# Feed-forward attention in a decoder kernel: the first group's queries in a bank of their own, the high part of its keys on VectorE, and the last group's high part behind the first exponentials

## The chip, the cores and the metric

The kernel runs on all 8 cores of one Trainium2 chip. Each core computes 128 of the 1024 rows of the output (4 sequences of 256 tokens; a pair of cores shares a sequence) and nothing is exchanged between cores. The metric is the device time of the slowest core in microseconds.

## What is computed

A decoder layer of three blocks with a norm behind each: causal self-attention with rotary positions (8 heads of 128), cross-attention to a context of 512 tokens (16 heads of 64, scores clipped), and a feed-forward block. The edit lies in the attention at the head of that last block:

```python
nx = _layernorm(x, ln1_w, ln1_b)
qkv = nx @ Wqkv + bqkv                       # 16 heads of 8
scores = jnp.einsum('bqhd,bkhd->bhqk', q, k) / jnp.sqrt(jnp.float32(HEAD_DIM))
scores = jnp.where(causal, scores, jnp.finfo(scores.dtype).min)
attn = jax.nn.softmax(scores, axis=-1)
out = jnp.einsum('bhqk,bkhd->bqhd', attn, v).reshape(B, S, D)
x = x + out @ Wo + bo
# then norm, gate with top 2 of 8 experts, all experts computed, final norm
```

Everything is float32.

## The kernel before

The order of each engine's instructions is written out by hand, one block per engine, and the engines are tied by named semaphores. There is no loop over tiles in the part that matters: each core has 128 queries and 256 keys, and the 16 heads of 8 values are worked on in four groups of four heads.

How a group is prepared: a head has only 8 values, but TensorE takes 32 partitions per row group. So the host repeats each head's weight columns four times, and the four copies carry the high and the low part of a split of the float32 value: TensorE writes queries (128 columns) and keys (256 columns) of group g into one PSUM bank (`group`, L666 to L672; `QK_BANK` = 0, 1, 2, 7). ScalarE forms the high part `f_hi` in the rounded type float32r, times a 0/1 pattern per partition, so that copies which shall stay whole get zero (`high`, L900 to L907, two instructions: queries, keys). VectorE subtracts it from the product plus bias and so writes the stack `f_st` (`stack`, L1071 to L1079, two instructions). The one product of 32 stacked rows then gives scores of full precision in one pass.

The groups are prepared in the order 0, 2, 1, 3 (`QK_ORDER`, L352); `stacked(g)` is a group's place in it, plus 1. Semaphore `f_QK` counts the groups that TensorE has written, `f_hid` ScalarE's high parts (two per group), `f_std` the finished stacks.

Then, per group and pair p of its heads: `group_scores` (L674, banks 3 to 6, one per head), `group_max` on VectorE (L1081, mask and row maximum, one custom instruction and one read of its accumulator per head), `group_exp` on ScalarE (L909, exponential with row sum), `group_probs` (L684, transposes on TensorE), `group_copy` on ScalarE or VectorE, and `group_outputs` (L694). The values of the block (`values`, L1095) come in between.

The order on each engine around the change:

- TensorE (L706 to L721): the four `group`s, scores (0,0) and (0,1), the value product once two stacks are done, four products on zeros that keep the clock up, scores (1,0), transposes (0,0), then a wait for the stack of group 3, one such product, scores (1,1), transposes (0,1), and so on.
- ScalarE (L924 to L931): four times `high`, then exponentials (0,0), (0,1), (1,0), copy, exponentials (1,1).
- VectorE (L1103 to L1111): stack 0, stack 2, maxima (0,0), stack 1, maxima (0,1), stack 3, maxima (1,0), values, maxima (1,1).

Behind the attention come its output product, a norm (L1128 to L1132), the gate and the eight experts, whose weights were loaded during the cross-attention.

Of the kernel before, what the change touches and what calls it, by code (L numbers as in the profile page):

```python
# [22 lines left out]
F32 = mybir.dt.float32  # L23
# [3 lines left out]
ALU = mybir.AluOpType  # L27
ACT = mybir.ActivationFunctionType
# [3 lines left out]
P = 128  # L32
# [10 lines left out]
FG = FH // 4  # L43
# [9 lines left out]
C_ID, C_MASK, C_IOTA, C_LOW = 0, P, 3 * P, 3 * P + E  # L53
# [22 lines left out]
def wait(eng, sem, n):  # L76

    if n > 0:
        eng.wait_ge(sem, n)
# [8 lines left out]
def build_program(nc, a, out):  # L88
    with ExitStack() as ctx:
        build(nc, ctx, a, out)  # L90


def build(nc, ctx, a, out):
    def sb(name, shape, dt=F32):
        return ctx.enter_context(nc.sbuf_tensor(name, shape, dt))

    def sem(name):
        return ctx.enter_context(nc.semaphore(name))

    def sems(text):  # L100
        return [sem(n) for n in text.split()]

    PS = ctx.enter_context(nc.psum_tensor("PS", [P, 8, 512], F32))

    def bank(i):
        return PS[:, i, :]
# [7 lines left out]
    def keep_clock(pe, n, o):  # L114

        for _ in range(n):
            pe.matmul(o, idle[:, 0:P], idle[:], start=True, stop=True)  # L117
# [3 lines left out]
    const = sb("const", [P, N_CONST])  # L121
    ident = const[:, C_ID:C_ID + P]
    vec = sb("vec", [P, N_VEC])
    qk_bias = sb("qk_bias", [P, 2, FG])
    low_bias = sb("low_bias", [P, 2, FG])
# [49 lines left out]
    f_wqk = sb("f_wqk", [P, 2 * FG * P])  # L175
    f_wv = sb("f_wv", [P, D])
    f_wo = sb("f_wo", [P, D])
    fT = sb("fT", [P, S])

    f_hi, f_st = sb("f_hi", [P, FG, 3 * P], F32R), sb("f_st", [P, FG, 3 * P], F32R)  # L180
# [90 lines left out]
    def ln2_apply(dve, ln, i, src, dst, tiles, done):  # L271
# [13 lines left out]
        "x_whi x_wlo x_ones x_kv x_kvout x_kprod x_pt x_ksum")  # L285
    x_Q, x_qT, x_S, x_exp, x_clip, x_s2, x_s1, x_O, x_D, x_rd, x_on, x_Y = sems(
        "x_Q x_qT x_S x_exp x_clip x_s2 x_s1 x_O x_D x_rd x_on x_Y")
    f_wq, f_qb, f_lb, f_T, f_act, f_QK, f_V, f_hid, f_std, f_zero, f_vsb, m2_x2b = sems(
        "f_wq f_qb f_lb f_T f_act f_QK f_V f_hid f_std f_zero f_vsb m2_x2b")
    g_S, g_max, g_exp, g_rd, g_F, g_frT, g_PT, g_pT0, g_pT1, g_O, g_oT, g_Y = sems(  # L290
        "g_S g_max g_exp g_rd g_F g_frT g_PT g_pT0 g_pT1 g_O g_oT g_Y")
    d_x3, d_res, d_T, d_nT, d_G, d_gl, d_top, d_ti, d_tf, d_w, d_e, d_one, d_g, e_bias = sems(
# [14 lines left out]


    KV_DVE = [j for j, (kind, n, _) in enumerate(KV) if kind == "key" and n >= 2]
    KV_ACT = [j for j in range(len(KV)) if j not in KV_DVE]  # L310

# [37 lines left out]


    QK_BANK = (0, 1, 2, 7)
    QK_ORDER = (0, 2, 1, 3)  # L352

    def stacked(g):

        return QK_ORDER.index(g) + 1

# [4 lines left out]
    with nc.Block() as block:  # L362
# [52 lines left out]
        def _(pe):  # L415
# [75 lines left out]
            for k in range(1, AH + 4):  # L491
# [17 lines left out]
                if 0 <= u < AH:  # L509
# [4 lines left out]
                    for j, (i, t) in enumerate(((0, 0), (0, 1), (1, 1))):  # L514
                        last = pe.matmul(PS[:, YB, i * D:(i + 1) * D], pT[:, u % 2, j * P:(j + 1) * P],  # L515
                                         v_sb[:, t, hs], start=(u == 0 and j == 0),
                                         stop=(u == AH - 1 and j > 0), skip_group_check=True)
# [145 lines left out]
            last.then_inc(f_T, 1)  # L663
            keep_clock(pe, IDLE_T, bank(QK_BANK[0]))

            def group(g):  # L666

                pe.wait_ge(f_act, 1)
                pe.wait_ge(f_wq, 1)
                pe.matmul(PS[:, QK_BANK[g], 0:P], f_wqk[:, g * P:(g + 1) * P], fT[:, 0:P], start=True, stop=True)  # L670
                pe.matmul(PS[:, QK_BANK[g], P:3 * P], f_wqk[:, (FG + g) * P:(FG + g + 1) * P], fT[:],
                          start=True, stop=True).then_inc(f_QK, 1)  # L672

            def group_scores(g, p):  # L674

                pe.wait_ge(f_std, stacked(g))
                wait(pe, g_exp, 4 * (g - 1) + 2 * p + 2)
                for hh in (2 * p, 2 * p + 1):
                    r = slice(32 * hh, 32 * hh + 32)
                    last = pe.matmul(PS[:, SB + hh, 0:S], f_st[r, g, 0:P], f_st[r, g, P:3 * P],  # L680
                                     start=True, stop=True, skip_group_check=True)
                last.then_inc(g_S, 1)

            def group_probs(g, p):  # L684

                wait(pe, (g_pT0, g_pT1)[p], g)
                pe.wait_ge(f_std, stacked(p))
                pe.wait_ge(g_exp, 4 * g + 2 * p + 2)
                for j in range(4):
                    last = pe.transpose(PS[:, PT + p, j * P:(j + 1) * P],  # L690
                                        fs[:, g % 2, 2 * p + j // 2, (j % 2) * P:(j % 2 + 1) * P], ident)
                last.then_inc(g_PT, 1)
# [12 lines left out]

            for g in QK_ORDER:  # L706
                group(g)
# [3 lines left out]
            for t in range(NT):  # L711
                last = pe.matmul(PS[:, VB, t * D:(t + 1) * D], fT[:, t * P:(t + 1) * P], f_wv[:],
                                 start=True, stop=True)
# [4 lines left out]
            pe.wait_ge(f_std, stacked(3))  # L718
            keep_clock(pe, 1, bank(QK_BANK[3]))
            group_scores(1, 1)  # L720
            group_probs(0, 1)  # L721
            keep_clock(pe, 1, bank(QK_BANK[3]))
            group_scores(2, 0)
# [3 lines left out]
            group_probs(1, 1)  # L727
            keep_clock(pe, 1, bank(QK_BANK[3]))
            group_scores(3, 0)
# [12 lines left out]
                      start=True, stop=True).then_inc(g_F, 1)  # L742
# [15 lines left out]
            for k in range(E + 1):  # L758
# [9 lines left out]
                if e >= 0:  # L768
# [4 lines left out]
                    for f in range(FT):  # L773
# [3 lines left out]
                                         start=(f == 0), stop=(f == FT - 1))  # L777
# [3 lines left out]
        def _(act):  # L781
# [46 lines left out]
            for k in range(2, AH + 3):  # L828
                u = k - 2
                if 0 <= u < AH:  # L830
                    act.wait_ge(a_max, u + 1)
                    for i in range(2):
                        cols = slice(S * i, S + P * i)
# [66 lines left out]
            def high(g):  # L900

                act.wait_ge(f_lb, 2)
                act.wait_ge(f_QK, stacked(g))
                for j, cols in enumerate((slice(0, P), slice(P, 3 * P))):
                    act.activation(f_hi[:, g, cols], PS[:, QK_BANK[g], cols], ACT.Identity,
                                   bias=low_bias[:, j, g:g + 1], scale=const[:, C_LOW + j:C_LOW + j + 1])\
                       .then_inc(f_hid, 1)  # L907

            def group_exp(g, p):  # L909

                wait(act, g_PT, 2 * (g - 2) + p + 1 if g >= 2 else 0)
                for hh in (2 * p, 2 * p + 1):
                    act.wait_ge(g_max, 4 * g + hh + 1)
                    act.activation(fs[:, g % 2, hh, :], PS[:, SB + hh, 0:S], ACT.Exp,  # L914
                                   bias=fmx[:, g % 2, hh:hh + 1], scale=-1.0, accum_out=fden[:, g, hh:hh + 1]).then_inc(g_exp, 1)
# [5 lines left out]
                act.copy(fpT[:, g % 2, 4 * p:4 * p + 4, :].rearrange("p a b -> p (a b)"), bank(PT + p))\  # L921
                   .then_inc((g_pT0, g_pT1)[p], 1)

            for g in QK_ORDER:  # L924
                high(g)
            group_exp(0, 0)
            group_exp(0, 1)
            group_exp(1, 0)
            group_copy(0, 0)
# [26 lines left out]
        def _(dve):  # L956
# [18 lines left out]
            for k in range(AH + 3):  # L975
# [29 lines left out]
                if 0 <= u < AH:  # L1005
# [4 lines left out]
                    for i in range(2):  # L1010
                        cols = slice(S * i, S + P * i)
# [56 lines left out]

            SB, PT, VB, OB, YB = 3, 0, 2, 2, 7

            def stack(g):  # L1071

                dve.wait_ge(f_qb, 2)
                dve.wait_ge(f_hid, 2 * stacked(g))
                for j, cols in enumerate((slice(0, P), slice(P, 3 * P))):
                    last = dve.scalar_tensor_tensor(f_st[:, g, cols], PS[:, QK_BANK[g], cols],  # L1076
                                                    qk_bias[:, j, g:g + 1], f_hi[:, g, cols].bitcast(F32),
                                                    ALU.add, ALU.subtract)
                last.then_inc(f_std, 1)  # L1079
# [15 lines left out]
            def values():  # L1095
# [3 lines left out]
                for t in range(NT):  # L1099
                    dve.tensor_tensor(fv_in[:, t], PS[:, VB, t * D:(t + 1) * D].rearrange(heads, g=FG, d=FD),  # L1100
                                      rows[:, 2, :].rearrange(heads, g=FG, d=FD), ALU.add).then_inc(f_vsb, 1)

            stack(0)  # L1103
            stack(2)
            group_max(0, 0)
            stack(1)
            group_max(0, 1)
            stack(3)
# [281 lines left out]
```

## Time and profile before

| | us |
|---|---|
| three timed runs | 137.12, 137.65, 137.66; median 137.65 |
| the profiled execution | 137.33 |
| its span on the slowest core (core 2) | 135.5 |
| spans of the eight cores | 134.8 to 135.5 |
| granted TensorE clock, mean of a core | 0.994 to 1.000 |

The profile is one execution. Its page gives busy time by engine; the chain of waits goes back from the last instruction to what released it at each step; the timelines give each engine's instructions with their starts, where neighbouring ones merge into one row with a count. PE is TensorE, DVE is VectorE, ACT is ScalarE; L914 is line 914 of the kernel. Starts are from the beginning of the span. ScalarE and VectorE overlap the end of one instruction with the start of the next, so that two starts are closer together than a duration.

The feed-forward attention lies between 95 and 113.6 us, the norm behind it ends at 115.8, the experts run to 131.9.

### The profile page before, as it was taken

How to read it: one execution, taken by the hardware profiler on the slowest of the kernel's cores; microseconds unless marked ns; L12 is line 12 of the kernel's file. 1: busy time of each engine (PE TensorE's matmuls, PEld its weight loads, DVE VectorE, ACT ScalarE, POOL GpSimd, SP SyncE). 2: the span in 40 equal slices, each digit the busy share in tenths (PEclk: the TensorE clock that was granted, in tenths of full speed). 3: DMA queues.
4: the chain of work that ended last, by engine and by line, in shares of the span. 5: the costliest groups of instructions: out<-in, count | busy, mean ns of one | idle time of the engine just before them, and what ended most of it. 6: DMA issues, size and time to landing. Idle time of an engine off the chain costs nothing.

```text
span 135.5 us, 3087 instructions; the slowest of 8 cores (134.8 to 135.5 us)
## 1 busy us (share of the span) xinstructions
PE 123.8 (91%) x1150; PEld 89.5 (66%) x1154; DVE 88.5 (65%) x229; ACT 69.8 (52%) x173; POOL 79.5 (59%) x86
## 2 busy tenths in 40 slices
PE   6878899999999988999999999989888999999980
PEld 2347768997788667567657756645655665699970
DVE  0367899989787746427869867664289872376331
ACT  3040868674873528553552550500398976377640
POOL 3037665999999798899699699934303421020001
PEclk9999999999999999999999999999999999999997
DMA  3899999930000698950000000000000000000000
GB/s 83 169 281 278 294 284 317 286 110 0 2 2 5 227 262 249 306 194 15 0 0 5 0 5 0 0 5 0 0 2 0 5 0 0 0 7 0 0 0 19
DMA packets 5342, 11.56 MB, mean 85 GB/s; under 512 B 848, under 2 KB 2256, under 8 KB 5328
## 3 DMA queue, kind: packets, MB, share of 16 engines
q1 hardware_dynamic: 4896, 10.85, 27.3%
q10 hardware_dynamic: 432, 0.52, 1.6%
q8 instruction: 9, 0.15, 0.4%
q14 instruction: 5, 0.04, 0.1%
HBM read 11.31 MB, written 0.07 MB: 84 GB/s over the span
## 4 chain that ended last, share of the span: by engine, by line
PE 51%; DVE 15%; issue 12%; POOL 8%; DMA 6%; ACT 5%; SPq 2%; POOLq 0%; DVEq 0%; ACTq 0%
PE PS L575 7%; PE PS L618 7%; DMA arena_a<-in_pack 6%; PE PS L515 4%; DVE xrd L1039 4%; PE PS L631 3%; POOL kT L1199 3%; POOL kT L1197 3%; PE PS L483 3%; PE PS L472 3%; PE PS L463 2%; PE PS L505 2%; ACT arena_x L914 2%; DVE f_st L1076 2%; PE PS L690 2%
## 5 line engine op out<-in xcount | busy, mean ns | idle before, releaser
L884 ACT ACTIVATE arena_x<-PS 128x1024 f32<-128x1024 f32 x16 | 15.5, 1023 | 16.7 <-PE PS L575 16.7
L1035 DVE TENSOR_SCALAR arena_x<-arena_x 128x1024 f32<-128x1024 f32 x16 | 15.3, 979 | 10.6 <-ACT arena_x L884 10.6
L575 PE MATMUL PS<-qS,kT 32*128 32x256 f32 x256 | 16.1, 387 | 0.7 <-POOL kT L1199 0.3
L618 PE MATMUL PS<-arena_x,xv 128*32 128x256 f32 x256 | 15.4, 381 | 0.4 <-DVE arena_x L1035 0.4
L575 PEld LDWEIGHTS PS<-qS,kT 32*128 32x128 f32 x256 | 12.6, 184 | 4.2 <-issue 3.1
L117 PE MATMUL PS<-idle 128*128 128x512 bf16 x49 | 13.8, 413 | 1.4 <-POOL idle L1202 1.3
L1219 POOL TENSOR_TENSOR arena_a<-arena_a 128x512 f32<-128x512 f32 x8 | 10.2, 1279 | 4.1 <-DVE arena_a L998 4.1
L618 PEld LDWEIGHTS PS<-arena_x,xv 128*32 128x32 f32 x256 | 8.0, 110 | 6.6 <-DVE arena_x L1035 1.2
L952 ACT ACTIVATE k_t<-PS,arena_a 128x128 f32<-128x128 f32 x32 | 9.1, 369 | 5.2 <-PE PS L762 5.2
L1252 POOL TENSOR_TENSOR xs_b<-arena_x 128x512 f32<-128x512 f32 x6 | 9.7, 1633 | 3.5 <-DVE arena_x L1035 3.5
L1252 POOL TENSOR_TENSOR xs<-arena_x 128x512 f32<-128x512 f32 x8 | 11.3, 1432 | 0.6 <-DVE arena_x L1035 0.6
L998 DVE TENSOR_TENSOR arena_a<-PS,arena_a 64x512 f32<-64x512 f32 x16 | 11.0, 688 | 0.2
L483 PE MATMUL PS<-xT,arena_a 128*128 128x256 f32 x32 | 8.4, 386 | 1.7 <-DMA arena_a<-in_pack 1.7
L117 PEld LDWEIGHTS PS<-idle 128*128 128x128 bf16 x53 | 5.5, 106 | 6.7 <-issue 1.9
L1039 DVE RECIPROCAL xrd<-PS 128x256 f32<-128x256 f32 x4 | 7.0, 1757 | 4.3 <-PE PS L590 1.8
L762 PE MATMUL PS<-nT,arena_a 128*128 128x128 f32 x64 | 8.6, 278 | 0.0
L1283 POOL TENSOR_TENSOR frc<-fden,minus 128x4 f32<-128x4 f32 x3 | 3.0, 1011 | 9.1 <-ACT arena_x L914 9.1
L775 PE MATMUL PS<-arena_a,k_t 128*128 128x128 f32 x64 | 8.3, 275 | 0.0
L244 POOL TENSOR_TENSOR lno_r<-lno_mv,half 128x1 f32<-128x1 f32 x1 | 0.6, 550 | 12.9 <-DVE lno_mv L234 12.9
L483 PEld LDWEIGHTS PS<-xT,arena_a 128*128 128x128 f32 x32 | 5.7, 189 | 3.7 <-issue 3.0
L762 PEld LDWEIGHTS PS<-nT,arena_a 128*128 128x128 f32 x64 | 7.8, 192 | 0.4 <-ACT nT L946 0.4
L914 ACT ACTIVATE arena_x<-PS,fmx 128x256 f32<-128x256 f32 x16 | 7.5, 488 | 0.5 <-DVE fmx L1084 0.4
(174 smaller groups left out, 288.3 us busy)
## 6 DMA issues: line engine op xcount, KB each, us to landing
arena_a<-in_experts SPq DMA_DIRECT2D x8, 514.0 KB, 8.8
arena_a<-in_pack SPq DMA_DIRECT2D x2, 512.0 KB, 9.2
arena_x<-in_pack SPq DMA_DIRECT2D x4, 256.0 KB, 10.5
arena_a<-in_pack SPq DMA_DIRECT2D x3, 256.0 KB, 9.0
xwq<-in_pack SPq DMA_DIRECT2D x1, 512.0 KB, 11.6
x_wo<-in_pack SPq DMA_DIRECT2D x1, 512.0 KB, 12.5
f_wqk<-in_pack SPq DMA_DIRECT2D x1, 512.0 KB, 13.1
fc_b<-in_fc_b SPq DMA_DIRECT2D x1, 512.0 KB, 13.8
```

Source lines behind the costliest of these rows:

```text
L117: pe.matmul(o, idle[:, 0:P], idle[:], start=True, stop=True)
L483: last = pe.matmul(PS[:, ROWS_BANK[u], j * S:(j + 1) * S], aw[:, ws], xT[:], start=True, stop=True)
L575: last = pe.matmul(PS[:, SB + i, c * S:(c + 1) * S], kT[r, n, part, ks], qS[r, n % 2, part * S:(part + 1) * S], start=(part == 0), stop=(p ...
L618: last = pe.matmul(PS[32 * i:32 * i + 32, out_bank(n), part * S:(part + 1) * S], xv[:, 2 * j + c, 4 * n + i, part, :], xp[:, s % 2, i, c, ...
L762: last = pe.matmul(PS[:, HB + k % 2, f * P:(f + 1) * P], experts[:, k, W1 + f * P:W1 + (f + 1) * P], nT[:], start=True, stop=True)
L884: act.activation(xp[:, s % 2, 2 * m:2 * m + 2, :, :].rearrange("p i c n -> p (i c n)"), PS[:, SB + 2 * m:SB + 2 * m + 2, :].rearrange("p a ...
L914: act.activation(fs[:, g % 2, hh, :], PS[:, SB + hh, 0:S], ACT.Exp, bias=fmx[:, g % 2, hh:hh + 1], scale=-1.0, accum_out=fden[:, g, hh:hh ...
L998: last = dve.tensor_tensor(rot[to, u % 2, 1, :].rearrange(both, w=2), raw[fr, :].rearrange(both, w=2), a_rope[fr, 1, :].unsqueeze(1).to_br ...
L1035: dve.tensor_scalar(p, p, CLIP_LO, CLIP_HI, ALU.max, ALU.min).then_inc(x_clip, 1)
L1039: dve.reciprocal(xrd[:], PS[:, QB, 0:S]).then_inc(x_rd, 1)
L1219: pool.tensor_tensor(rot[:, k % 2, 0, :], rot[:, k % 2, 0, :], rot[:, k % 2, 1, :], ALU.add)\
L1252: pool.tensor_tensor(to, xp[:, s % 2, hs, 0, :], xp[:, s % 2, hs, 1, :], ALU.add).then_inc(x_s2, 1)
```

## The change

1. TensorE, group 0 alone: the keys' product comes first, still into bank 0, and raises a semaphore of its own (`f_K0`); the queries' product follows into bank 5 and raises `f_QK`.
2. ScalarE, group 0 alone: only the queries' high part, from bank 5.
3. VectorE: a new `first_stack` in place of `stack(0)`. It forms the keys' high part itself (one `tensor_scalar` with two per-partition operands), waits for that, subtracts for the keys, and then, once ScalarE's high part is there, for the queries.
4. The counts of `f_hid` fall by one for the other groups.
5. ScalarE: `high` of group 3 moves from before to behind the exponentials of the first two heads.

```diff
--- before.py
+++ after.py
@@ -285,8 +285,8 @@
         "x_whi x_wlo x_ones x_kv x_kvout x_kprod x_pt x_ksum")
     x_Q, x_qT, x_S, x_exp, x_clip, x_s2, x_s1, x_O, x_D, x_rd, x_on, x_Y = sems(
         "x_Q x_qT x_S x_exp x_clip x_s2 x_s1 x_O x_D x_rd x_on x_Y")
-    f_wq, f_qb, f_lb, f_T, f_act, f_QK, f_V, f_hid, f_std, f_zero, f_vsb, m2_x2b = sems(
-        "f_wq f_qb f_lb f_T f_act f_QK f_V f_hid f_std f_zero f_vsb m2_x2b")
+    f_wq, f_qb, f_lb, f_T, f_act, f_QK, f_V, f_hid, f_std, f_zero, f_vsb, m2_x2b, f_K0, f_k0 = sems(
+        "f_wq f_qb f_lb f_T f_act f_QK f_V f_hid f_std f_zero f_vsb m2_x2b f_K0 f_k0")
     g_S, g_max, g_exp, g_rd, g_F, g_frT, g_PT, g_pT0, g_pT1, g_O, g_oT, g_Y = sems(
         "g_S g_max g_exp g_rd g_F g_frT g_PT g_pT0 g_pT1 g_O g_oT g_Y")
     d_x3, d_res, d_T, d_nT, d_G, d_gl, d_top, d_ti, d_tf, d_w, d_e, d_one, d_g, e_bias = sems(
@@ -349,6 +349,7 @@
 
 
     QK_BANK = (0, 1, 2, 7)
+    Q0_BANK = 5
     QK_ORDER = (0, 2, 1, 3)
 
     def stacked(g):
@@ -667,6 +668,12 @@
 
                 pe.wait_ge(f_act, 1)
                 pe.wait_ge(f_wq, 1)
+                if g == 0:
+                    pe.matmul(PS[:, QK_BANK[0], P:3 * P], f_wqk[:, FG * P:(FG + 1) * P], fT[:],
+                              start=True, stop=True).then_inc(f_K0, 1)
+                    pe.matmul(PS[:, Q0_BANK, 0:P], f_wqk[:, 0:P], fT[:, 0:P], start=True, stop=True)\
+                      .then_inc(f_QK, 1)
+                    return
                 pe.matmul(PS[:, QK_BANK[g], 0:P], f_wqk[:, g * P:(g + 1) * P], fT[:, 0:P], start=True, stop=True)
                 pe.matmul(PS[:, QK_BANK[g], P:3 * P], f_wqk[:, (FG + g) * P:(FG + g + 1) * P], fT[:],
                           start=True, stop=True).then_inc(f_QK, 1)
@@ -901,8 +908,9 @@
 
                 act.wait_ge(f_lb, 2)
                 act.wait_ge(f_QK, stacked(g))
-                for j, cols in enumerate((slice(0, P), slice(P, 3 * P))):
-                    act.activation(f_hi[:, g, cols], PS[:, QK_BANK[g], cols], ACT.Identity,
+                for j, cols in enumerate((slice(0, P), slice(P, 3 * P))[0:1 if g == 0 else 2]):
+                    b = Q0_BANK if g == 0 else QK_BANK[g]
+                    act.activation(f_hi[:, g, cols], PS[:, b, cols], ACT.Identity,
                                    bias=low_bias[:, j, g:g + 1], scale=const[:, C_LOW + j:C_LOW + j + 1])\
                        .then_inc(f_hid, 1)
 
@@ -921,9 +929,10 @@
                 act.copy(fpT[:, g % 2, 4 * p:4 * p + 4, :].rearrange("p a b -> p (a b)"), bank(PT + p))\
                    .then_inc((g_pT0, g_pT1)[p], 1)
 
-            for g in QK_ORDER:
+            for g in QK_ORDER[0:3]:
                 high(g)
             group_exp(0, 0)
+            high(QK_ORDER[3])
             group_exp(0, 1)
             group_exp(1, 0)
             group_copy(0, 0)
@@ -1068,10 +1077,25 @@
 
             SB, PT, VB, OB, YB = 3, 0, 2, 2, 7
 
+            def first_stack():
+
+                keys = slice(P, 3 * P)
+                dve.wait_ge(f_lb, 2)
+                dve.wait_ge(f_qb, 2)
+                dve.wait_ge(f_K0, 1)
+                dve.tensor_scalar(f_hi[:, 0, keys], PS[:, QK_BANK[0], keys], const[:, C_LOW + 1:C_LOW + 2],
+                                  low_bias[:, 1, 0:1], ALU.mult, ALU.add).then_inc(f_k0, 1)
+                dve.wait_ge(f_k0, 1)
+                dve.scalar_tensor_tensor(f_st[:, 0, keys], PS[:, QK_BANK[0], keys], qk_bias[:, 1, 0:1],
+                                         f_hi[:, 0, keys].bitcast(F32), ALU.add, ALU.subtract)
+                dve.wait_ge(f_hid, 1)
+                dve.scalar_tensor_tensor(f_st[:, 0, 0:P], PS[:, Q0_BANK, 0:P], qk_bias[:, 0, 0:1],
+                                         f_hi[:, 0, 0:P].bitcast(F32), ALU.add, ALU.subtract).then_inc(f_std, 1)
+
             def stack(g):
 
                 dve.wait_ge(f_qb, 2)
-                dve.wait_ge(f_hid, 2 * stacked(g))
+                dve.wait_ge(f_hid, 2 * stacked(g) - 1)
                 for j, cols in enumerate((slice(0, P), slice(P, 3 * P))):
                     last = dve.scalar_tensor_tensor(f_st[:, g, cols], PS[:, QK_BANK[g], cols],
                                                     qk_bias[:, j, g:g + 1], f_hi[:, g, cols].bitcast(F32),
@@ -1100,7 +1124,7 @@
                     dve.tensor_tensor(fv_in[:, t], PS[:, VB, t * D:(t + 1) * D].rearrange(heads, g=FG, d=FD),
                                       rows[:, 2, :].rearrange(heads, g=FG, d=FD), ALU.add).then_inc(f_vsb, 1)
 
-            stack(0)
+            first_stack()
             stack(2)
             group_max(0, 0)
             stack(1)
```

## Rows read from the trace of the kernel before

**Rows 1.** The page: busy time by engine, share of the span.

```profile
PE 123.8 (91%) x1150; PEld 89.5 (66%) x1154; DVE 88.5 (65%) x229; ACT 69.8 (52%) x173; POOL 79.5 (59%) x86
```

**Rows 2.** Chain of waits, 93 to 116 us: start, duration, what set the end.

```profile
97.55 0.92 ACT f_hi L905 x2
...
99.37 0.74 DVE f_st L1076 x2
...
103.30 1.03 ACT arena_x L914 x4
...
104.47 0.39 PE PS L680 x2
```

**Rows 3.** Timeline of TensorE, 96 to 104 us: start, duration, line, tiles, count, idle before.

```profile
96.53 0.49 PE L670 MATMUL PS<-fT,f_wqk 128*128 128x128 f32 x2
96.86 0.60 PE L671 MATMUL PS<-fT,f_wqk 128*128 128x256 f32 x2
...
98.82 0.60 PE L671 MATMUL PS<-fT,f_wqk 128*128 128x256 f32 x2
99.38 0.39 PE L680 MATMUL PS<-f_st 32*128 32x256 f32 x4
...
102.93 0.39 PE L117 MATMUL PS<-idle 128*128 128x512 bf16 x1
103.25 0.38 PE L680 MATMUL PS<-f_st 32*128 32x256 f32 x2
```

**Rows 4.** Timeline of ScalarE, 98.8 to 104.7 us (first rows from narrower windows).

```profile
98.36 0.91 ACT L905 ACTIVATE f_hi<-PS,low_bias,const 128x128 fp32r<-128x128 f32 x2
...
99.15 0.47 ACT L905 ACTIVATE f_hi<-PS,low_bias,const 128x128 fp32r<-128x128 f32 x1
...
99.50 0.58 ACT L905 ACTIVATE f_hi<-PS,low_bias,const 128x256 fp32r<-128x256 f32 x1
...
100.74 0.51 ACT L914 ACTIVATE arena_x<-PS,fmx 128x256 f32<-128x256 f32 x1
...
101.92 0.47 ACT L914 ACTIVATE arena_x<-PS,fmx 128x256 f32<-128x256 f32 x1
...
103.77 0.47 ACT L914 ACTIVATE arena_x<-PS,fmx 128x256 f32<-128x256 f32 x1
...
104.22 0.58 ACT L921 COPY arena_x<-PS 128x512 f32<-128x512 f32 x1
```

**Rows 5.** Timeline of VectorE, 98 to 103 us.

```profile
98.58 1.54 DVE L1076 SCALAR_TENSOR_TENSOR f_st<-PS,qk_bias,f_hi 128x128 fp32r<-128x128 f32 x4 [2.67 <-ACT f_hi L905]
100.03 0.42 DVE L1084 CUSTOM_DVE_ANT_0 PS<-PS,const 128x256 f32<-128x256 f32 x1
100.37 0.14 DVE L1084 DVE_READ_ACCUMULATOR2_ANT fmx<- 128x1 f32 x1
...
100.76 0.74 DVE L1076 SCALAR_TENSOR_TENSOR f_st<-PS,qk_bias,f_hi 128x128 fp32r<-128x128 f32 x2
...
102.13 0.74 DVE L1076 SCALAR_TENSOR_TENSOR f_st<-PS,qk_bias,f_hi 128x128 fp32r<-128x128 f32 x2
```

**Rows 6.** VectorE's groups by form: count, busy us, mean ns of one, idle before.

```profile
L1012 DVE TENSOR_SCALAR arena_a<-PS,rden 128x256 f32<-128x256 f32 x8 | 3.9, 484 | 0.3
...
L1012 DVE TENSOR_SCALAR arena_a<-PS,rden 128x128 f32<-128x128 f32 x8 | 2.7, 342 | 0.0
...
L274 DVE TENSOR_SCALAR norm<-PS,ln_mv,ln_r 128x128 f32<-128x128 f32 x2 | 0.7, 405 | 0.8 <-POOL ln_r L269 0.8
```

**Rows 7.** Busy time of TensorE in single stretches (count), granted clock, DMA.

```profile
2.20:3.10 0.90, 0.90 (x4) 1.00 0.86 189
4.90:5.80 0.90, 0.90 (x6) 1.00 0.84 101
...
9.40:10.70 1.30, 0.03 (x2) 1.00 0.99 291
...
90.00:92.70 2.70, 1.99 (x25) 1.00 0.00 0
```

## The prediction

> **What bounds the kernel now.** I read the page first: the span is 135.5 us, TensorE is busy in 91% of it, and no other engine in more than two thirds [rows 1]. That says little about the edit, which touches some 4 us, so the second view is the chain of waits over the feed-forward attention [rows 2]. There the end is set in turn by: the query and key product of group 0 on TensorE, ScalarE's high part of group 0 (0.92 us), VectorE's low parts of groups 0 and 2 (0.74 us for the second), then VectorE without a break up to 103.28 (maxima and low parts of groups 1 and 3), then ScalarE's exponentials of group 1, and from 104.47 mostly TensorE. VectorE is thus the bound from 98.6 to 103.3, and within it the reader is to see one place where it still follows ScalarE: group 2's low part starts at 99.37, 0.05 us after group 0's ended, because its high part had only just ended. Everything behind the attention (norm, experts) starts from its result, so a shift at 103.3 reaches the end undiminished: there is no input from outside the chain behind it, and the tail from 119.7 on is TensorE's own row of expert products.
>
> The third view is the timelines of the three engines [rows 3, 4, 5]. Their starts give cadences, which I use in place of durations, as neighbouring instructions overlap.
>
> **Step 1, TensorE.** Four groups are multiplied at a pace of 0.65 us (their key parts from 96.86 to 98.82, three steps) [rows 3]. Keys first instead of queries first is the same work: the first product begins after its weights, about 96.64, and 256 columns take 0.60 to their end, so group 0's keys are there at 97.24 (before: 97.46) and its queries, in bank 5, at 97.46. Groups 2, 1 and 3 stay where they are: keys of group 2 at 96.86 + 0.65 + 0.60 = 98.11, of group 1 at 98.77, of group 3 at 99.42. TensorE is free for the first scores from about 99.25, whatever the stack does.
>
> **Step 2, the first stack.** VectorE gets one more instruction, group 0's high key part. No row has this form (256 columns out of PSUM, two per-partition scalars); the nearest are one scalar with 256 columns, 484 ns, and 128 columns with one and with two scalars, 342 and 405 ns [rows 6]. That gives 484 + 63 = 0.55 us; bounds 0.42 and 0.60. It starts at 97.24 + 0.08 = 97.32 and ends at 97.87; the low key part (0.48) ends at 98.37 and the low query part at about 98.62, with ScalarE's one query instruction (97.55 to 98.01) long done. Before, the stack ended at 99.32 [rows 5], so it is 0.70 us earlier. That is mostly not worth anything: the first scores can't start before 99.25 (step 1; 99.38 before) [rows 3], and VectorE's next item needs ScalarE. The added instruction lies in time in which VectorE idles (2.67 us ahead of 98.58 before, some 0.6 us between the stacks afterwards), so it costs nothing at either bound. Without that cover it would cost its 0.4 to 0.6 us.
>
> **Step 3, ScalarE is relieved.** It loses one 256-column instruction, so it waits for group 2's keys: 98.11 + 0.09 = 98.20 in place of 98.36 (the 0.09 is 97.46 to 97.55). From there 0.35 for the query part (99.15 to 99.50) and 0.58 for the key part [rows 4]: high part of group 2 at 99.13, VectorE's stack of group 2 at 99.22 instead of 99.37. **Gain so far 0.15 us**; the bound is TensorE's pace now. Group 1's high part ends at 99.92, before VectorE asks at 100.6.
>
> **Step 4, the last group's high part behind the first exponentials.** VectorE: stack of group 2 99.22, maximum of head 0 from 99.88 (0.66 later, as before), its result 0.48 later (100.03 to the end of the read at 100.51), 100.36 [rows 5]. ScalarE, no longer busy with group 3, starts that head's exponential at 100.39; before it started at 100.74, behind the last high part [rows 4]. That is 0.35 earlier. The second head's exponential follows 0.47 later (as 103.77 follows 103.30) at 100.86, and group 3's high part 0.45 after it (as the copy at 104.22 follows 103.77), at 101.31 [rows 2, 4]. Its two instructions need 0.35 and 0.58 to 0.60: end 102.25. VectorE follows 0.10 behind (98.47 to 98.58 in [rows 2]): stack of group 3 at **102.35**.
>
> When does VectorE want it? In the new order without a stall: 99.88, two maxima (0.73, from 100.03 to 100.76), stack of group 1 and two maxima (1.37, from 100.76 to 102.13): 101.98, against 102.13 before [rows 5]. So the edit adds a wait of 0.37 us in an engine that had none, and group 3's stack starts 102.35 - 102.13 = **0.22 us later than before**. Queued behind the waiting instruction on VectorE are the maxima of group 1, the values and every later maximum; ScalarE's exponentials of group 1 wait for them (103.30 before [rows 4]), and TensorE's scores of group 1's second half wait for the stack itself (102.93 before [rows 3]). The exponentials of heads 2 and 3 move behind the high part too: 102.11 and 102.58 instead of 101.92 and 102.39, end 103.15, just ahead of the scores that need their banks (103.25 before [rows 3], 103.47 now), and of group 1's exponentials (103.52): no further price. POOL waits for them for its reciprocals and is not on the chain. No DMA is issued in this stretch and no queue is moved past another.
>
> **Sum.** +0.22 with these cadences; if the waits between engines are 0.03 shorter each, +0.17. I take **+0.2 us**; bounds 0.0 (every cadence of step 4 at its shortest row) and +0.35. On the profiled execution, 137.33 us (span 135.5 and 1.83 around it), that gives 137.53. The three timed runs have a median of 137.65, 0.32 above the profiled one, and would give 137.85. I take the middle, 137.7.
>
> The Trainium skill, "ScalarE: Activation LUTs", section "What ACT_TABLE_LOAD costs", prices an ACTIVATE at 186 ns + 0.833 ns per column, plus 93 ns for each per-partition operand, with 93 ns of overlap. An estimate from it puts group 3's two high parts at 0.39 + 0.59 = 0.97 us, where the rows have 0.95; the sum would be 0.02 higher.
>
> **Rivals.**
> **A, the gain of step 3 survives.** Group 3's high part is there in time, and the 0.15 us reach the end: 137.18 on the profiled scale, 137.35 on mine. It needs step 4's chain of two exponentials and two high parts to be 0.37 us shorter than its rows sum to. For it: the exponentials start 0.35 earlier, and I have no row of an Identity right behind an exponential's accumulator read. Against it: a Copy behind one keeps the 0.45 cadence (103.77 to 104.22) [rows 4].
> **B, the first stack was the bound.** Its 0.70 us reach the end: 137.0. Against it: TensorE is in the group products until 99.25 [rows 3], and VectorE's second stack needs ScalarE.
> **C, slower: the clock.** The late stack leaves TensorE idle after the first transposes from about 102.6 to 103.1, before its clock-keeping product that waits for the stack; before, it waited hardly at all [rows 3]. If the granted clock fell to its lower level there, products would cost double: 512-column products began 0.42 apart at the start of the span and 0.21 later, 4 against 6 in 0.9 us [rows 7]. An estimate from that start: some 2.8 us at the low level, of which half is lost, 1.4 us more, 139.1. It decides once the granted clock shows less than 1.00. Against it: an idle gap of 1.27 us at 9.4 and one of 0.71 us at 90.9 left it at 1.00 [rows 7], and this gap is shorter. The same skill, "TensorE: Matmul & The Clock Gate", section "HAM oscillation — how this bites in real kernels", says that idle gaps of TensorE let the gate fall back to half rate; in the rows here the gaps named did not.
> **D, the edit doesn't do what it says**, for instance since the two engines' reads of group 0 disturb each other: they are in different banks (0 and 5), so at most the 0.1 to 0.2 us of one instruction, within the range.
>
> **How the numbers follow.** Forecast (a net loss of 0 to 0.35) 0.72; A 0.16; B 0.03; C 0.04; D and the rest 0.05, to both sides. The four executions known span 0.54 us (137.12 to 137.66), which is more than the effect, so the range is set by them: 137.1 (A, from a low run) to 138.3 (upper bound +0.35 on the highest run, and D). 0.5% is 0.69 us, and this is about what a measurement of this kernel can tell from no change: faster by more 0.04 (B and scatter), within it 0.88, slower by more 0.08 (C, D, scatter).
>
> **What the changed profile would show.** Step 1: group 0's key product ends about 0.2 before its queries. Step 2: first stack ends near 98.6 (relative to a first product at 96.53), with 0.6 us of idle VectorE behind it. Step 3: second stack 0.15 earlier. Step 4: the first exponential 0.35 earlier, and VectorE idle for 0.3 to 0.4 us ahead of group 3's stack, waiting for ScalarE's high part; the chain of waits passes through exponential, high part, stack of group 3. If VectorE has no idle time there, step 4 is wrong and A holds. If the exponentials of group 1 start at the old distance from the first product while VectorE did wait, something I did not see absorbs it. A granted clock under 1.00 in the attention is C.

## The result, and the profile after

The changed kernel takes 137.94 us in the median of 10 runs, the kernel before 137.64 in as many, beside it. The ratio is 1.0034, with a 95% interval from 1.0023 to 1.0045: **0.47 us slower, between 0.32 and 0.62**. The forecast was 0.2 us slower, and 137.7 us for the changed kernel. The two medians lie only 0.30 us apart; the ratio leaves out one disturbed run of each ten, and the means of the nine others lie 0.44 us apart.

The page of the changed kernel says as little as that of before [rows 1]; the clock row stays at its top throughout.

```profile
PE 125.7 (92%) x1154; PEld 89.8 (66%) x1154; DVE 89.3 (66%) x230; ACT 69.4 (51%) x172; POOL 79.3 (58%) x86
...
PEclk9999999999999999999999999999999999999999
```

To compare traces that begin their attention at slightly different times, I count from the start of the first group product on TensorE (96.53 before, 96.66 after), and take as the end VectorE's last multiply of the attention (`foT`). Before, its row is:

```profile
113.25 0.29 DVE L1125 TENSOR_TENSOR foT<-PS,frT 128x128 f32<-128x128 f32 x1 [1.62 <-PE PS L701]
```

That is 16.72 behind the first product. The changed kernel, VectorE's timeline on its slowest core:

```profile
97.50 0.54 DVE L1086 TENSOR_SCALAR f_hi<-PS,const,low_bias 128x256 fp32r<-128x256 f32 x1 [1.46 <-PE PS L672]
98.08 0.48 DVE L1089 SCALAR_TENSOR_TENSOR f_st<-PS,qk_bias,f_hi 128x256 fp32r<-128x256 f32 x1
98.48 0.34 DVE L1092 SCALAR_TENSOR_TENSOR f_st<-PS,qk_bias,f_hi 128x128 fp32r<-128x128 f32 x1
99.35 0.89 DVE L1100 SCALAR_TENSOR_TENSOR f_st<-PS,qk_bias,f_hi 128x128 fp32r<-128x128 f32 x2 [0.53 <-ACT f_hi L913]
100.16 0.42 DVE L1108 CUSTOM_DVE_ANT_0 PS<-PS,const 128x256 f32<-128x256 f32 x1
...
100.88 0.74 DVE L1100 SCALAR_TENSOR_TENSOR f_st<-PS,qk_bias,f_hi 128x128 fp32r<-128x128 f32 x2
...
102.60 0.74 DVE L1100 SCALAR_TENSOR_TENSOR f_st<-PS,qk_bias,f_hi 128x128 fp32r<-128x128 f32 x2 [0.20 <-ACT f_hi L913]
...
113.70 0.29 DVE L1149 TENSOR_TENSOR foT<-PS,frT 128x128 f32<-128x128 f32 x1 [1.62 <-PE PS L708]
```

The end comes 113.70 - 96.66 = 17.04 behind the first product: **0.32 us later than before**, and 0.35 on the average of the eight cores (16.69 to 16.72 before, 17.04 to 17.06 after). The trace thus holds the lower part of what the timed runs show. The reader is to see two things in the rows. Group 3's stack (102.60) waits for ScalarE's high part, which it never did before [rows 5]. And the stack of group 2 (99.35) takes 0.89 us for its two instructions; every other pair of this form takes 0.74, as the one at 100.88. A narrower window shows where:

```profile
99.76 0.48 DVE L1100 SCALAR_TENSOR_TENSOR f_st<-PS,qk_bias,f_hi 128x256 fp32r<-128x256 f32 x1
```

The second half starts 0.41 us behind the first. Before it was 0.27, from 99.37 [rows 2] to 99.64:

```profile
99.64 0.47 DVE L1076 SCALAR_TENSOR_TENSOR f_st<-PS,qk_bias,f_hi 128x256 fp32r<-128x256 f32 x1
```

TensorE and ScalarE of the same core:

```profile
96.66 0.70 PE L672 MATMUL PS<-fT,f_wqk 128*128 128x256 f32 x2
97.20 0.39 PE L674 MATMUL PS<-fT,f_wqk 128*128 128x128 f32 x2
...
99.48 0.39 PE L687 MATMUL PS<-f_st 32*128 32x256 f32 x4
...
101.84 0.38 PE L687 MATMUL PS<-f_st 32*128 32x256 f32 x2
...
103.40 0.39 PE L117 MATMUL PS<-idle 128*128 128x512 bf16 x1 [0.59 <-DVE f_st L1100]
103.72 0.38 PE L687 MATMUL PS<-f_st 32*128 32x256 f32 x2
```

```profile
97.68 0.46 ACT L913 ACTIVATE f_hi<-PS,low_bias,const 128x128 fp32r<-128x128 f32 x1 [1.07 <-PE PS L674]
98.34 1.72 ACT L913 ACTIVATE f_hi<-PS,low_bias,const 128x128 fp32r<-128x128 f32 x4 [0.20 <-PE PS L678]
100.67 0.47 ACT L922 ACTIVATE arena_x<-PS,fmx 128x256 f32<-128x256 f32 x1 [0.62 <-DVE fmx L1108]
...
101.14 0.46 ACT L922 ACTIVATE arena_x<-PS,fmx 128x256 f32<-128x256 f32 x1
...
101.59 0.91 ACT L913 ACTIVATE f_hi<-PS,low_bias,const 128x128 fp32r<-128x128 f32 x2
102.38 0.48 ACT L922 ACTIVATE arena_x<-PS,fmx 128x256 f32<-128x256 f32 x1
...
103.77 0.47 ACT L922 ACTIVATE arena_x<-PS,fmx 128x256 f32<-128x256 f32 x1 [0.36 <-DVE fmx L1108]
```

The chain of waits now goes through the exponentials and the moved high part, where before it stayed on VectorE [rows 2]:

```profile
98.34 0.92 ACT f_hi L913 x2
...
101.14 0.56 ACT arena_x L922 x2
101.69 0.81 ACT f_hi L913 x2
...
102.60 0.75 DVE f_st L1100 x2
...
103.40 0.39 PE PS L117
```

### The profile page after: what moved, and what is told of

The parts are those of the page before. It is cut to its first block, busy times and chain, and to the rows that moved or that the text cites. A ratio compares the mean times of both kernels' runs of the same rounds, so it can differ in the third digit from the quotient of the medians.

```text
span 136.0 us, 3091 instructions; the slowest of 8 cores (135.1 to 136.0 us)
## 1 busy us (share of the span) xinstructions
PE 125.7 (92%) x1154; PEld 89.8 (66%) x1154; DVE 89.3 (66%) x230; ACT 69.4 (51%) x172; POOL 79.3 (58%) x86
## 4 chain that ended last, share of the span: by engine, by line
PE 59%; DVE 13%; issue 12%; POOL 9%; ACT 4%; POOLq 0%; DVEq 0%; ACTq 0%
PE PS L576 7%; PE PS L619 7%; PE PS L117 7%; PE PS L516 4%; DVE xrd L1048 4%; PE PS L632 3%; PE PS L697 3%; POOL kT L1223 3%; POOL kT L1221 3%; PE PS L484 3%; PE PS L473 3%; PE PS L464 2%; PE PS L506 2%; PE PS L708 2%; DVE arena_x L1044 2%
## 5 line engine op out<-in xcount | busy, mean ns | idle before, releaser
L891 ACT ACTIVATE arena_x<-PS 128x1024 f32<-128x1024 f32 x16 | 15.5, 1022 | 16.7 <-PE PS L576 16.7
L117 PE MATMUL PS<-idle 128*128 128x512 bf16 x53 | 16.3, 441 | 1.9 <-POOL idle L1226 1.3
L782 PEld LDWEIGHTS PS<-arena_a,k_t 128*128 128x128 f32 x64 | 7.7, 192 | 0.0
```

What stands on the lines that cost most here:

```text
L782: last = pe.matmul(PS[:, EB[e % 3], 0:D], hT[:, e % 2, f, :], experts[:, e, W2 + f * D:W2 + (f + 1) * D], start=(f == 0), stop=(f == FT - 1))
L891: act.activation(xp[:, s % 2, 2 * m:2 * m + 2, :, :].rearrange("p i c n -> p (i c n)"), PS[:, SB + 2 * m:SB + 2 * m + 2, :].rearrange("p a ...
```

## The experiments

All were timed in five rounds beside the kernel before. **Distance** is that from the first group product to the last multiply.

| run | what it is | distance, us | ratio to before | 95% interval |
|---|---|---|---|---|
| before | | 16.69 to 16.72 | 1 | |
| after | the change | 17.04 to 17.06 | 1.0034 | 1.0023 to 1.0045 |
| e1 | first stack only | 16.69 to 16.72 | 1.0008 | 0.9997 to 1.0020 |
| e2 | late high part only | 17.04 to 17.07 | 1.0031 | 1.0020 to 1.0042 |
| e3 | after, VectorE's code shifted by two | 16.90 to 16.94 | 1.0021 | 1.0011 to 1.0032 |
| e4 | e1, shifted by two | 16.54 to 16.56 | 0.9986 | 0.9977 to 0.9995 |
| e5 | before, shifted by one | 16.84 to 16.86 | 1.0005 | 0.9995 to 1.0015 |
| e6 | e3, first maxima ahead of the second stack | 16.49 to 16.51 | 0.9990 | 0.9981 to 0.9999 |
| e7 | e6, high part of group 3 early again | 16.49 to 16.51 | 0.9987 | 0.9977 to 0.9997 |

The distances are given over the eight cores of the profiled execution. The rows below are of the slowest core; its first group product stands beside each.

**e1 and e2: each part alone.** e1 is the changed kernel with this on ScalarE put back:

```diff
-            for g in QK_ORDER[0:3]:
+            for g in QK_ORDER:
                 high(g)
             group_exp(0, 0)
-            high(QK_ORDER[3])
```

> The changed kernel with ScalarE's order put back: group 3's high part before the first exponentials. So only the first stack's part of the change is left. The measure beside the time is the distance from the first group product on TensorE to the last multiply of the attention on VectorE: 16.72 us before, 17.04 after the change. My theory: TensorE's pace lets the second stack start 0.15 earlier, and nothing waits for group 3's high part, so the distance falls by 0.15 against before, to 16.57; if the second half of group 2's stack starts 0.14 late here as it did in the changed kernel (0.41 behind the first half in place of 0.27), 16.71, and the time is as before. VectorE has no idle time ahead of group 3's stack. Rival (the added VectorE instruction is what costs, not the moved one): the distance stays near 17.0 and the time 0.3 to 0.5 us over before.

e2 is the kernel before with that order of ScalarE, and nothing else of the change.

> The kernel before with only ScalarE's order changed: group 3's high part behind the first two exponentials. My theory: the first exponential starts when its maximum is there (100.54 where the first product is at 96.53), the second 0.47 later, the high part from 101.46 to 102.40, so VectorE starts group 3's stack at 102.50 in place of 102.13: distance 16.72 + 0.37 = 17.09, time 0.37 us (0.27%) over before, VectorE idle for 0.3 to 0.4 ahead of that stack. Rival (the moved part is free or gains, since the first exponentials start earlier): distance 16.72 or less.

VectorE's timeline of e1, then of e2:

```profile
99.48 0.89 DVE L1099 SCALAR_TENSOR_TENSOR f_st<-PS,qk_bias,f_hi 128x128 fp32r<-128x128 f32 x2 [0.53 <-ACT f_hi L913]
...
102.38 0.74 DVE L1099 SCALAR_TENSOR_TENSOR f_st<-PS,qk_bias,f_hi 128x128 fp32r<-128x128 f32 x2
...
113.49 0.29 DVE L1148 TENSOR_TENSOR foT<-PS,frT 128x128 f32<-128x128 f32 x1 [1.61 <-PE PS L708]
```

```profile
98.58 1.54 DVE L1077 SCALAR_TENSOR_TENSOR f_st<-PS,qk_bias,f_hi 128x128 fp32r<-128x128 f32 x4 [2.67 <-ACT f_hi L905]
...
102.48 0.74 DVE L1077 SCALAR_TENSOR_TENSOR f_st<-PS,qk_bias,f_hi 128x128 fp32r<-128x128 f32 x2 [0.21 <-ACT f_hi L905]
...
113.60 0.29 DVE L1126 TENSOR_TENSOR foT<-PS,frT 128x128 f32<-128x128 f32 x1 [1.61 <-PE PS L701]
```

e1 (first product at 96.78): the distance is 113.49 - 96.78 = 16.71, as expected for the case with the late second half: the stack of group 2 starts 2.70 behind the first product (2.84 before), takes 0.89, and nothing is left of the gain. Group 3's stack has no idle time ahead of it. The added VectorE instruction (0.54) costs nothing; that rival falls. e2 (96.53): group 3's stack starts at 102.48 (expected 102.50) after idle time that ended with ScalarE's high part, 0.35 later than before [rows 5], and the distance, 113.60 - 96.53 = 17.07, grows by 0.35. **The whole loss of the change is the moved high part**; the first stack's gain of 0.15 is eaten by its own late second half.

**e3 and e4: the 0.14 us of the second half.** Both have this in `first_stack`, in time in which VectorE idles; e3 is otherwise the changed kernel, e4 otherwise e1.

```diff
                 dve.wait_ge(f_lb, 2)
+                for _ in range(4):
+                    dve.wait_ge(f_lb, 2)
```

> The changed kernel with four repeated waits (already fulfilled) at the head of the first stack on VectorE, where that engine idles. They change nothing but the place of all later instructions in VectorE's code, by two instructions. Theory P (the 0.14 us by which the second half of group 2's stack is late comes from its place in the code, as all eight cores show it to the same 0.01 us): that half starts 0.27 behind the first half again, distance 16.90, 0.14 us under the changed kernel. Theory Q (the 0.14 comes from what the other engines do at that moment, as scores and group 1's high part): it stays at 0.41, distance 17.04, time as the changed kernel, 0.3 to 0.5 us over before.

> Both: the first stack's part of the change alone, with the four repeated waits. Theory P: distance 16.57, 0.15 us (0.11%) under before; this would be the fastest of the four. Theory Q: 16.71, as before.

VectorE's timeline of e3, then of e4:

```profile
99.56 0.74 DVE L1102 SCALAR_TENSOR_TENSOR f_st<-PS,qk_bias,f_hi 128x128 fp32r<-128x128 f32 x2 [0.53 <-ACT f_hi L913]
...
102.66 0.74 DVE L1102 SCALAR_TENSOR_TENSOR f_st<-PS,qk_bias,f_hi 128x128 fp32r<-128x128 f32 x2 [0.21 <-ACT f_hi L913]
...
113.78 0.29 DVE L1151 TENSOR_TENSOR foT<-PS,frT 128x128 f32<-128x128 f32 x1 [1.62 <-PE PS L708]
```

```profile
99.34 0.74 DVE L1101 SCALAR_TENSOR_TENSOR f_st<-PS,qk_bias,f_hi 128x128 fp32r<-128x128 f32 x2 [0.53 <-ACT f_hi L913]
...
102.09 0.73 DVE L1101 SCALAR_TENSOR_TENSOR f_st<-PS,qk_bias,f_hi 128x128 fp32r<-128x128 f32 x2
...
113.20 0.29 DVE L1150 TENSOR_TENSOR foT<-PS,frT 128x128 f32<-128x128 f32 x1 [1.62 <-PE PS L708]
```

The stack of group 2 is back to 0.74 in both. e3 has 113.78 - 96.87 = 16.91, 0.13 under the changed kernel. e4 has 113.20 - 96.65 = 16.55, the 0.15 that TensorE's pace gives, and its ratio lies wholly under 1: the first stack's part alone, without this stall, beats the kernel before by 0.14% (0.05% to 0.23%).

**e5: the stall put into the kernel before.**

```diff
             def stack(g):
 
+                for _ in range(3 if g == 0 else 0):
+                    dve.wait_ge(f_qb, 2)
                 dve.wait_ge(f_qb, 2)
```

> The kernel before with three repeated waits (already fulfilled) ahead of the first stack on VectorE, which shift its later code by one instruction, in time in which the engine idles. Theory P (one place in VectorE's code costs 0.14 us to whatever instruction stands there; in the kernel before that is the first maximum, which is queued behind a running instruction and hides it): the shift puts the second half of group 2's stack on that place, as in the changed kernel. It starts 0.41 behind the first half in place of 0.27, the distance from the first group product to the last multiply grows from 16.70 to 16.84, the time by 0.14 us (0.1%). Theory Q (the repeated waits of the earlier runs helped by something else than the place): nothing changes, 16.70.

```profile
98.94 1.65 DVE L1078 SCALAR_TENSOR_TENSOR f_st<-PS,qk_bias,f_hi 128x128 fp32r<-128x128 f32 x4 [2.69 <-ACT f_hi L905]
...
113.71 0.29 DVE L1127 TENSOR_TENSOR foT<-PS,frT 128x128 f32<-128x128 f32 x1 [1.62 <-PE PS L701]
```

The four instructions of the stacks of groups 0 and 2 now take 1.65 as against 1.54 [rows 5] (a row runs from its first start to its last end; here its first start is 0.03 later behind the product than before, so it grows by less than the stall). The stack of group 2 starts at the same 2.84 behind the first product; its second half follows 0.40 later instead of 0.27, on all eight cores, and the distance is 113.71 - 96.86 = 16.85. Repeated waits thus cost 0.13 here and gained 0.13 in e3: what decides is which instruction stands at one place of VectorE's code, not the waits. The traces confirm that it is one place: counting VectorE's records from the start, waits included, the late instruction is the 188th on all eight cores of the changed kernel, of e1 and of e5. In the kernel before and in e2 the 188th is the first maximum, in e3 and e4 the wait ahead of group 2's stack, and in e6 and e7 the first maximum again, which has to wait for its scores there. The timed ratio, 1.0005 (0.9995 to 1.0015), can't tell 0.1% from nothing; the traces can. Near that place in time lies a single packet of the queue by which engines load their instructions. The DMA view's row of that queue, in a window of 0.4 us, for the changed kernel (100.3 to 100.7) and for e3 (98.7 to 99.1):

```profile
q14 instruction: 1, 0.01, 7.1%
```

```profile
q14 instruction: 1, 0.01, 7.7%
```

On most cores the packet comes 3.75 us behind the first product in the changed kernel and in e1, 3.9 in the kernel before, in e2 and in e5, and 1.95 to 2.0 in e3, e4, e6 and e7 (up to 0.3 later on single cores). It moved by 1.8 us when only VectorE's code was shifted by two, so I take it for VectorE's load of code; the shift by one in e5 left it where it was. In the changed kernel, in e1 and in e5 it comes, on most cores, 0.65 us behind the start of the late instruction. That the load and the stall have one cause, the passage from one block of code to the next, fits all these traces, but it is not shown: no run took the load away, and this stays open.

The Trainium skill, "Runtime: NRT & Kernel Launch", section "Instruction fetch mechanics", says that an engine's instruction memory is refilled in blocks by a DMA queue of its own, and that passing a boundary is mostly hidden. By that rule the second half would have started 0.27 behind the first and the distance would have been 17.04 - 0.14 = 16.90; the change's trace shows 0.41 and 17.04. My reading, which no run separates from others, is that it is hidden where the engine still has work queued, and that here VectorE had just been waiting and had none.

**e6 and e7: does the early first stack pay if its scores and maxima come early too?** On top of e3 (e6) and of e4 (e7):

```diff
-            for g in QK_ORDER:
+            for g in QK_ORDER[0:3]:
                 group(g)
             group_scores(0, 0)
+            group(QK_ORDER[3])
             group_scores(0, 1)
...
-            keep_clock(pe, 4, bank(PT))
+            keep_clock(pe, 3, bank(PT))
...
             first_stack()
-            stack(2)
             group_max(0, 0)
+            stack(2)
             stack(1)
```

> The changed kernel with the shift, and besides the first scores ahead of group 3's product on TensorE (and three clock-keeping products in place of four behind the values), and on VectorE the first two maxima ahead of group 2's stack. My theory: the early first stack was worth nothing because the first scores stood behind four groups of products and the maxima behind a stack that waits for ScalarE; now the maxima fill VectorE's idle time of 0.6 us. Scores at 2.14 behind the first product, maxima from 2.52, stack of group 2 at 3.25, of group 1 at 3.90, of group 3 due at 5.27; the late high part of group 3 ends at about 5.1 and no longer holds it up. Distance 16.70 - 0.15 - 0.18 = 16.37, time 0.33 us (0.24%) under before. Rival (TensorE or ScalarE takes over as the bound, since values and scores of group 1 come behind the later stack of group 2): 16.5 to 16.7.

> As the run before, with group 3's high part ahead of the first exponentials as in the kernel before. If the moved part costs nothing once the first maxima come early, both have the same distance, 16.37. If its late place pays, since ScalarE then does the first exponentials while group 3's product is still to come, this one is 0.1 to 0.3 longer; if the late place still holds up group 3's stack, this one is shorter by what VectorE idled ahead of it.

VectorE's timeline of e6, and its row of ScalarE:

```profile
98.56 0.34 DVE L1095 SCALAR_TENSOR_TENSOR f_st<-PS,qk_bias,f_hi 128x128 fp32r<-128x128 f32 x1
99.39 0.43 DVE L1111 CUSTOM_DVE_ANT_0 PS<-PS,const 128x256 f32<-128x256 f32 x1 [0.48 <-PE PS L687]
...
100.12 1.39 DVE L1103 SCALAR_TENSOR_TENSOR f_st<-PS,qk_bias,f_hi 128x128 fp32r<-128x128 f32 x4
...
102.14 0.74 DVE L1103 SCALAR_TENSOR_TENSOR f_st<-PS,qk_bias,f_hi 128x128 fp32r<-128x128 f32 x2
...
113.24 0.29 DVE L1152 TENSOR_TENSOR foT<-PS,frT 128x128 f32<-128x128 f32 x1 [1.61 <-PE PS L708]
```

```profile
100.91 0.94 ACT L914 ACTIVATE f_hi<-PS,low_bias,const 128x128 fp32r<-128x128 f32 x2
```

The distance is 113.24 - 96.74 = 16.50, not 16.37, and 0.05 under e4 instead of 0.18. The order works as meant, but the first maximum starts 2.65 behind the first product instead of 2.52: the first stack ends at 98.90, 2.16 behind (I had counted on scores that start at 2.14), the scores take 0.39 from 98.96, and both heads of the pair are released together. VectorE still idles 0.48 there; ahead of group 2's stack it was 0.53. The rival's number (16.5 to 16.7) came out, but not for the rival's reason: behind that first maximum VectorE has no idle time up to group 1's maxima, so neither TensorE nor ScalarE became the bound there. My own 16.37 was wrong by the 0.13 with which that maximum starts late. What e6 and e7 do settle is the moved part: ScalarE's late high part of group 3 ends at 101.85, VectorE asks for it at 102.14, and both kernels start that stack 5.40 behind the first product and have the same distance. Where the consumer comes late enough, the late high part costs nothing. It doesn't gain either. e4, e6 and e7 are equally fast as far as the intervals tell, and e4 is the simplest.

## Why the prediction came out as it did

- **What bounds the kernel.** Right: VectorE is the bound from the stack of group 2 to the maxima of group 1, and each trace carries a shift there to the end undiminished (e2: 0.35 at the stack, 0.35 at the last multiply).
- **Step 1, TensorE.** Right for the group products: group 0's keys end 0.70 behind the first product (forecast 0.71), the queries 0.93 (0.93). The first scores start at 99.48, 2.82 behind, where 2.72 was forecast; this cost nothing, as the maxima stand behind group 2's stack.
- **Step 2, first stack.** The added instruction takes 0.54 (forecast 0.55) and is hidden, as e1 shows. The stack ends at 98.82, 2.16 behind the first product, where 2.09 was forecast: VectorE, which waits for three semaphores there, starts 0.14 after the product, not 0.08. That the 0.63 us by which the stack is earlier are worth nothing was right too.
- **Step 3, group 2's stack 0.15 earlier.** Its start was right (2.69 behind, forecast 2.69), the gain behind it was not: the second half's 0.14 us late start took it back. **This is the term that was missing.** I let VectorE's second instruction follow at the cadence of before; the shift of the code put it at the place where the engine stalls, and the step is e1's 16.71 in place of 16.57.
- **Step 4, the late high part.** Right in its order and its cadences: first exponential once its maximum is there, the next 0.47 later, the high part 0.45 after that, its end at 102.50, VectorE 0.10 behind. Counted from the second half of group 2's stack, all of it is within 0.02 of the forecast. Counted from the first product, it is late by step 3: the first exponential at 4.01 instead of 3.86, so that it gains 0.20 on before and not 0.35, and group 3's stack at 5.94 instead of 5.82, and against before 5.60. VectorE's idle time ahead of it is 0.20 us in the row, since the row counts it from the end of the accumulator read at 102.40, and 0.35 from when it would have started.
- **The sum.** Forecast +0.22 from the rows, taken as +0.2. The traces have +0.35, the timed runs +0.47 (0.32 to 0.62). The term mis-sized is step 3's, by 0.14, which brings the sum of the rows to 0.36; what is between that and 0.47 is within the interval. In absolute terms 137.7 was forecast and 137.94 measured. The stated range, 137.1 to 138.3, would have held rival A's 137.35 and the kernel before as well, so the time alone does not bear the forecast out; the rows and e2 do.
- **Rival A** (the gain survives) fell to e2: the wait is there, with the price of the rows. But e4 shows that the gain it spoke of is real without the moved part. **Rival B** fell: the early first stack alone gives 0.15 (e4) and not 0.70. **Rival C** needed the granted clock to fall; TensorE did idle 0.59 us ahead of its product at 103.40, forecast 0.5, and the clock row stayed at its top. That row alone is weak evidence, as it reads 1.00 also at the start of the span, where products began 0.42 apart [rows 7]; but from group 3's stack to the last multiply it takes 11.12 us before and 11.10 after, so nothing slowed down behind the gap. **Rival D**: the reads of banks 0 and 5 by two engines show no longer durations (0.48 and 0.34 for VectorE's two, 0.46 for ScalarE's).

## What to carry to other kernels

Before work is moved on one engine so that something starts earlier there, ask when its consumer on the other engine wants it: here the first exponentials started 0.2 us earlier and no one needed them, while the last stack waited 0.35 us on the engine that sets the end. Taking an instruction from a busy engine into another's idle time was free here (e1), but it pays only as far as the next bound behind it, here TensorE's pace of one group per 0.65 us. And when an effect of 0.1% is at stake, compare starts against a common event in the trace, on all cores: an added instruction can shift an unrelated one into a stall of the same size as the gain.

## What the hardware showed that I had not expected

One place in VectorE's code, the 188th record, costs 0.13 to 0.14 us where it falls on the second instruction behind a wait: the instruction standing there starts 0.40 to 0.41 us behind a 128-column one instead of 0.27, on all eight cores of three kernels (the changed one, e1, e5), and one packet of the instruction queue follows about 0.65 us later. Whether that load is the cause stays open. In the kernel before, the same place falls on the first maximum, which stands behind a running instruction and starts on time.
